# Down product of ten of the sixteen experts in three rounded passes, and a new order of pieces

### What does this kernel compute?

```python
gate = silu(einsum('ech,ehi->eci', xg, rg))      # 128 -> 512
up = einsum('ech,ehi->eci', xg, ru)
eout = einsum('eci,eih->ech', gate * up, rd)     # 512 -> 128, the down product
contrib = eout * (w * valid)[..., None]
routed = zeros_like(xf).at[dispatch.reshape(-1)].add(contrib.reshape(-1, h))
shared = silu(x @ sg) * (x @ su) @ sd
return shared + routed
```

### What was edited?

In ten experts (4, 5, 6 of layer 0 and 0 to 6 of layer 1, 40 slots) the down product is made in three rounded passes. ScalarE rounds the hidden product and the expert's down weights, DVE subtracts to get the remainders (GpSimd for the weights of four experts), and the parts lie over storage that is free at that time: the raw weight ring, `sums`, the weights themselves and the attention's tiles. In those slots the down product comes three slots after gate and up instead of two. The four tables have a new order: among other things the filler products (`warm`) are gone, and DVE's first pieces stand in another order.

```diff
...
-    (-52, "transpose", 0), (-13, "route", 0), (-11, "transpose", 1), (1, "rank", 0), (3, "route", 1),
...
-    (126, "a_out", 0), (126, "a_gram", 2), (126, "a_pv", 1), (126, "a_gq", 2), (126, "a_mix", 1), (127, "a_out", 1),
-    (127, "a_kq", 2), (127, "transpose", 4), (127, "warm", 6), (128, "route", 4), (129, "a_pv", 2), (130, "rank", 4),
...
+    (-86, "transpose", 0), (-70, "route", 0), (-54, "transpose", 1), (0, "rank", 0), (0, "transpose", 2),
+    (3, "route", 1), (7, "rank", 1), (9, "route", 2), (9, "transpose", 3), (11, "slot_map", 0), (12, "rank", 2),
...
+    (124, "a_out", 0), (125, "a_gram", 2), (125, "a_pv", 1), (126, "a_mix", 1), (126, "a_gq", 2), (126, "a_out", 1),
+    (126, "transpose", 4), (126, "a_kq", 2), (129, "route", 4), (132, "a_pv", 2), (133, "a_mix", 2),
...
+    (40, "split", 18), (44, "split", 19), (52, "round_down", 4), (66, "round_down", 5), (71, "round_down", 6),
...
+    (140, "transpose", 6), (140, "round_down", 0), (141, "a_pv", 3), (142, "a_mix", 3), (144, "gate", 4),
+    (145, "gate", 5), (148, "apply", 7), (150, "transpose", 7), (151, "gate", 6), (156, "gate", 7),
+    (161, "round_down", 1), (162, "round_down", 2), (189, "round_down", 3),
...
-    (-103, "start", 0), (-27, "ln", 0), (-25, "ln_var", 0), (-21, "ln", 1), (-19, "ln_var", 1), (-16, "apply", 0),
-    (-11, "ln", 2), (-11, "transpose", 0), (-11, "ln_var", 2), (-11, "ln", 3), (-10, "rms", 0), (-5, "rms", 1),
...
+    (-104, "ln", 0), (-57, "ln_var", 0), (-54, "start", 0), (-44, "apply", 0), (-44, "ln", 1), (-39, "ln_var", 1),
+    (-32, "transpose", 0), (-32, "rms", 0), (-30, "rms", 1), (-20, "ln", 2), (-18, "ln_var", 2), (-18, "rms", 2),
...
+    (27, "split", 13), (34, "split", 14), (39, "split", 18), (43, "split", 19), (65, "low_down", 4),
+    (76, "low_down", 5), (81, "low_down", 6), (107, "combine", 0), (109, "a_stats", 0), (110, "a_var", 0),
...
-    ("ffn_pow", 0), ("ffn_pow", 1), ("split", 0), ("ffn_pow", 2), ("ffn_rms", 0), ("split", 1), ("ffn_rms", 1),
...
+    ("ffn_pow", 0), ("ffn_pow", 1), ("split", 0), ("ffn_rms", 0), ("ffn_pow", 2), ("split", 1), ("split", 2),
...
+    ("ffn_pow", 6), ("ffn_rms", 6), ("ffn_pow", 7), ("ffn_rms", 7), ("gather", 1, 0), ("low_down", 0),
+    ("gather", 1, 1), ("gather", 1, 2), ("gather", 1, 3), ("low_down", 1), ("low_down", 2), ("gather", 1, 4),
+    ("add_outputs", 1, 0), ("gather", 1, 5), ("low_down", 3), ("gather", 1, 6), ("add_outputs", 1, 1),
...
+    first_rounded = (4, 0)
+    ROUNDED = [n for n, (u, k, tiles, ht, N) in enumerate(slots)
+               if units[u][0] == EXPERT and units[u][2] >= first_rounded[units[u][1]]
+               and units[u][2] < E - 1]
+
+    def down_step(n):
+        if n in EARLY_DOWN:
+            return n + 1
+        return n + 3 if n in ROUNDED else n + 2
...
-                early = 1 if i == E - 1 else 0
-                at(engine, 2 * (last_slot[u] + 2 - early) + 1, "out_copy", u)
-                at(engine, 2 * (last_slot[u] + 3 - early), "out_turn", u)
+                at(engine, 2 * down_step(last_slot[u]) + 1, "out_copy", u)
+                if engine == DVE:
+                    for j in range(NB):
+                        at(engine, 2 * down_step(last_slot[u]) + 2 + j, "out_turn", (u, j))
+                else:
+                    at(engine, 2 * down_step(last_slot[u]) + 2, "out_turn", u)
...
-        gram = sb("gram", [P, BPC, P])
-        gq = sb("gq", [P, BPC, P])
+        att_at = nc.sbuf_base
+        att = sb("att", [P, 5 * BPC * P])
+        gram, gq, pv, mix, zb = (att[:, i * BPC * P:(i + 1) * BPC * P].rearrange("p (b q) -> p b q", b=BPC) for i in range(5))
...
+        RH_RING = 4
+
+        def rounded_over(name, shape, offset):
+            return nc.alloc_sbuf_tensor_at(name, shape, F32R, offset=offset)
+
+        wd_hi_raw = rounded_over("wd_hi_raw", [P, RAW_RING, PIECE], raw_at)
+        wd_hi_sums = rounded_over("wd_hi_sums", [P, E // 2, HT_EXPERT * P], sums_at)
+        wd_lo = rounded_over("wd_lo", [P, HT * P], wd_at)
+        hid_hi = rounded_over("hid_hi", [P, RH_RING, CAP], xaT_at)
+        hid_lo = rounded_over("hid_lo", [P, RH_RING, CAP], att_at)
+
+        def wd_cols(e):
+            return slice((HT_SHARED + e * HT_EXPERT) * P, (HT_SHARED + (e + 1) * HT_EXPERT) * P)
+
+        def wd_hi(e):
+            return wd_hi_raw[:, e - E // 2, :] if e >= E // 2 else wd_hi_sums[:, e, :]
+
+        def hid_slot(n):
+            return ROUNDED.index(n) % RH_RING
+
+        def hid(n):
+            o = hid_slot(n) * CAP
+            return att[:, o:o + CAP]
+
+        def ring_wait(eng, n):
+
+            if n in ROUNDED:
+                i = ROUNDED.index(n)
+                free = ROUNDED[i - RH_RING] if i >= RH_RING else None
+            else:
+                free = max([m for m in range(n) if m not in ROUNDED and m % H_RING == n % H_RING], default=None)
+            if free is not None:
+                eng.wait_ge(down_done, free + 1)
...
-                pe.wait_ge(hidden_done, n + 1)
+                if n in ROUNDED:
+                    pe.wait_ge(hid_lo_done, ROUNDED.index(n) + 1)
+                else:
+                    pe.wait_ge(hidden_done, n + 1)
...
+                elif n in ROUNDED:
+                    e = units[u][2]
+                    if k == 0:
+                        pe.wait_ge(wd_lo_done[e], 1)
+                    hi, lo = wd_hi(e)[:, k * P:(k + 1) * P], wd_lo[:, ht * P:(ht + 1) * P]
+                    h_hi, h_lo = hid_hi[:, hid_slot(n), :], hid_lo[:, hid_slot(n), :]
+                    pe.matmul(psD[u % 2][:, 0:N], hi, h_hi, start=(k == 0), stop=False)
+                    pe.matmul(psD[u % 2][:, 0:N], hi, h_lo, start=False, stop=False)
+                    mm = pe.matmul(psD[u % 2][:, 0:N], lo, h_hi, start=False, stop=(k == tiles - 1))
...
-                    if half == 1 and 2 <= n < NSLOT + 2 and n - 2 not in EARLY_DOWN:
-                        down(n - 2)
-                    if half == 1 and n - 1 in EARLY_DOWN:
-                        down(n - 1)
+                    if half == 1:
+                        for m in range(max(0, n - 3), min(n, NSLOT)):
+                            if down_step(m) == n:
+                                down(m)
...
+            def round_down(e):
+
+                if e < E // 2:
+                    act.wait_ge(combined, CHUNKS - 1 + e // 2)
+                else:
+                    act.wait_ge(lo_split, PIECES - len(POOL_SPLITS))
+                    act.wait_ge(lo_split_pool, len(POOL_SPLITS))
+                act.wait_ge(down_in[1], 16)
+                act.copy(wd_hi(e), wd[:, wd_cols(e)]).then_inc(wd_hi_done[e], 1)
+
+            def round_hidden(n):
+
+                act.wait_ge(hidden_done, n + 1)
+                if units[slots[n][0]][1] == 1:
+                    act.wait_ge(attn_ps, CHUNKS)
+                ring_wait(act, n)
+                act.copy(hid_hi[:, hid_slot(n), :], hid(n)).then_inc(hid_hi_done, 1)
...
+                        round_hidden(n - 1)
...
+                ring_wait(dve, n)
...
-                    dve.tensor_tensor(Hd[:, n % H_RING, 0:N], S[:, n % 2, 0:N], psU[n % 2][:, 0:N], ALU.mult)\
-                        .then_inc(hidden_done, 1)
+                    dve.tensor_tensor(hid(n) if n in ROUNDED else Hd[:, n % H_RING, 0:N], S[:, n % 2, 0:N],
+                                      psU[n % 2][:, 0:N], ALU.mult).then_inc(hidden_done, 1)
+
+            def low_hidden(n):
+                dve.wait_ge(hid_hi_done, ROUNDED.index(n) + 1)
+                dve.tensor_tensor(hid_lo[:, hid_slot(n), :], hid(n), hid_hi[:, hid_slot(n), :].bitcast(F32), ALU.subtract)\
+                   .then_inc(hid_lo_done, 1)
+
+            def low_down(e):
+                dve.wait_ge(wd_hi_done[e], 1)
+                if e < first_rounded[0]:
+                    dve.wait_ge(down_done, last_slot[unit_of[(EXPERT, 0, e)]] + 1)
+                cols = wd_cols(e)
+                dve.tensor_tensor(wd_lo[:, cols], wd[:, cols], wd_hi(e).bitcast(F32), ALU.subtract).then_inc(wd_lo_done[e], 1)
...
+                        low_hidden(n - 1)
...
+            def low_down(e):
+                pool.wait_ge(wd_hi_done[e], 1)
+                if e < first_rounded[0]:
+                    pool.wait_ge(down_done, last_slot[unit_of[(EXPERT, 0, e)]] + 1)
+                cols = wd_cols(e)
+                pool.tensor_tensor(wd_lo[:, cols], wd[:, cols], wd_hi(e).bitcast(F32), ALU.subtract).then_inc(wd_lo_done[e], 1)
...
```

More of the change, by code:

```diff
@@ L29 @@
-    (126, "a_out", 0), (126, "a_gram", 2), (126, "a_pv", 1), (126, "a_gq", 2), (126, "a_mix", 1), (127, "a_out", 1),
-    (127, "a_kq", 2), (127, "transpose", 4), (127, "warm", 6), (128, "route", 4), (129, "a_pv", 2), (130, "rank", 4),
-    (131, "transpose", 5), (133, "a_mix", 2), (134, "a_out", 2), (135, "route", 5), (136, "a_gram", 3),
-    (136, "a_turn", 3), (137, "a_gq", 3), (137, "rank", 5), (138, "a_kq", 3), (139, "transpose", 6),
```

(113 more changed lines are left out.)

### Where does the old version spend its time?

One profiled execution on the slowest core, in us unless ns is written; L12 is line 12 of the kernel. 1 busy time (PEld: TensorE's weight loads), 2 busy tenths in 40 slices (PEclk: granted clock), 3 DMA queues, 4 the chain that ended last, 5 costly groups with the idle time before them and its releaser, 6 DMA issues.

```text
span 302.5 us, 5544 instructions
## 1 busy us (share of the span) xinstructions
PE 286.4 (95%) x1862; PEld 252.2 (83%) x1862; DVE 205.8 (68%) x749; ACT 125.6 (42%) x284; POOL 132.9 (44%) x153
## 2 busy tenths in 40 slices
PE   0698999999999999999989999999999999999996
PEld 0587888798888888899877989988898888888886
DVE  4999897586566543794879989887455556644564
ACT  2563643455444433273545374332334344433221
POOL 6792313777877753021012230201762777774000
PEclk9999999999999999999999999999999999999999
DMA  7569925385111100620000002101220111110481
GB/s 210 199 184 338 357 61 170 90 287 184 31 47 44 46 35 24 204 75 3 0 0 2 1 2 71 39 1 38 44 44 11 44 44 47 44 46 36 139 245 35
DMA packets 25935, 26.62 MB, mean 88 GB/s; under 512 B 2866, under 2 KB 19380, under 8 KB 25780
## 3 DMA queue, kind: packets, MB, share of 16 engines
q1 hardware_dynamic: 18052, 18.49, 19.1%
q0 software_dynamic: 3072, 5.31, 6.4%
q10 hardware_dynamic: 4784, 2.48, 2.8%
HBM read 16.25 MB, written 10.01 MB: 87 GB/s over the span
## 4 chain that ended last, share of the span: by engine, by line
PE 85%; DVE 9%; DMA 2%; issue 1%; POOL 1%; ACT 0%; ACTq 0%; DVEq 0%
PE psD L516 16%; PE psD L523 11%; PE psG L441 8%; PE psU L441 7%; PE psU L443 7%; PE psG L442 7%; PE psU L442 7%; PE psG L443 7%; PE psM L592 2%; PE psM L599 2%; PE psM L554 1%; PE psM L617 1%; PE psM L657 1%; DVE stat L839 1%; DMA wr<-w_router 1%
## 5 line engine op out<-in xcount | busy, mean ns | idle before, releaser
L713 ACT ACTIVATE S<-psG 128x512 f32<-128x512 f32 (+1 forms) x127 | 65.7, 517 | 126.5 <-PE psU L443 124.4
L828 DVE TENSOR_TENSOR Hd<-S,psU 128x512 f32<-128x512 f32 (+1 forms) x127 | 73.9, 582 | 51.2 <-ACT S L713 48.4
L516 PE MATMUL psD<-wd,Hd 128*128 128x128 f32 x480 | 64.6, 276 | 0.0
L516 PEld LDWEIGHTS psD<-wd,Hd 128*128 128x128 f32 x480 | 61.7, 191 | 3.5
L1173 POOL DMA_INDIRECT xg<-rows,slot_row x48 | 45.9, 956 | 29.2 <-DVE slot_row L976 15.3
L1187 POOL DMA_INDIRECT sums<-yw,home x48 | 45.9, 956 | 26.8 <-DVE yw L1017 15.2
L523 PE MATMUL psD<-Hd,wd 128*128 128x320 f32 x128 | 44.6, 432 | 0.0
L1134 POOL TENSOR_TENSOR rstd<-var_eps,mhalf 128x4 f32<-128x4 f32 x11 | 11.1, 1013 | 63.3 <-DVE var_eps L849 63.3
L441 PE MATMUL psG<-xT_hi,wgu_hi 128*128 128x512 f32 (+1 forms) x67 | 32.5, 485 | 1.2 <-DVE Hd L828 1.0
L441 PE MATMUL psG<-xgT_hi,wgu_hi 128*128 128x320 f32 x64 | 29.8, 465 | 0.3 <-DVE xgT_lo L987 0.3
L441 PE MATMUL psU<-xT_hi,wgu_hi 128*128 128x512 f32 (+1 forms) x67 | 26.1, 390 | 0.0
(11 more groups left out here) (158 smaller groups left out, 520.6 us busy)
## 6 DMA issues: line engine op xcount, KB each, us to landing
raw<-w_gate_up SPq DMA_DIRECT2D x20, 256.0 KB, 3.5
sums<-zeros SPq DMA_DIRECT2D x16, 256.0 KB, 6.9
sums<-sums SPq DMA_DIRECT2D x16, 256.0 KB, 3.2
rows<-XN ACTq DMA_DIRECT2D x8, 262.0 KB, 3.6
wd<-w_down SPq DMA_DIRECT2D x1, 2048.0 KB, 9.5
X<-x SPq DMA_DIRECT2D x3, 256.0 KB, 5.1
xg<-rows,slot_row POOLq DMA_INDIRECT x48, 2.6
sums<-yw,home POOLq DMA_INDIRECT x48, 2.2
```

The lines of the kernel that those rows point to most:

```text
L516: mm = pe.matmul((psM[0] if late else psD[u % 2])[:, tokens], Hd[:, n % H_RING, tokens], wd[:, ht * P:(ht + 1) * P], start=(k == 0 and t i ...
L713: act.activation(S[:, n % 2, 0:N], psG[n % 2][:, 0:N], ACT.Silu).then_inc(silu_done, 1)
L828: dve.tensor_tensor(Hd[:, n % H_RING, 0:N], S[:, n % 2, 0:N], psU[n % 2][:, 0:N], ALU.mult)\
```

### What were the times without the change?

| what | value |
|---|---|
| median of 3 runs | 304.97 us (304.05 to 305.12) |
| the profiled execution | 304.28 us, span 302.5 us |
| busy over the span: TensorE, DVE, GpSimd, ScalarE | 95%, 68%, 44%, 42% |
| busy from 219.5 to 263.6 us (experts of layer 1): TensorE, DVE, ScalarE, GpSimd | 44.10, 25.30, 17.30, 28.92 us |
| chain that ended last, by engine | PE 85%, DVE 9%, DMA 2% |
| first TensorE instruction | 9.26 us, after a wait for DVE |

### Did it help?

About level: a run takes 0.14% more time than it did.

| | before | after |
|---|---|---|
| median | 304.72 us (304.05 to 305.22, 20 runs) | 305.14 us (305.00 to 305.33, 20 runs) |
| profiled execution, span | 304.28 us, 302.5 us | 305.28 us, 303.5 us |
| busy 219.5 to 263.6 us: TensorE, DVE, ScalarE | 44.10, 25.30, 17.30 us | 42.33, 37.15, 25.38 us |

The ratio after to before is 1.0014, with a 95% interval of 1.0008 to 1.0020: no change that matters, a shade slower. The forecast was 301.5 us.

A forecast was written before the change was run, and what follows sets the result against it. TensorE was taken to bound the kernel where the change acts: 305.0 - 3.6 (rounded passes) - 1.0 (earlier start) + 1.2 (waits for DVE) gave about 301.5 us, with 299.0 to 304.3 holding it 8 times in 10.

The forecast's parts named there:

- Three rounded passes for one float32 product: Down product on TensorE: 0.44 us instead of about 0.53, 0.09 us for each of 40 slots, about 3.6 us off.
- Handover and waits of 1.2 us: Rounded slots: some products wait for DVE, over 90% busy in layer 1's stretch; an estimated 1.2 us taken off the gain.
- The new order gives 1 us: Kernel start: DVE's constant preparation moves behind the first normalisation statistics, so normalised rows and first weights' rounding start 1 us earlier.
- The way to the other side: Rounded slots: full DVE, late hidden products, TensorE waits 0.2 us in each of 40, about 309 us; slower by over 0.5%: 0.11.

### Why was the prediction wrong: DVE was held while GpSimd subtracted?

The measured outcome, 305.14 us where 301.5 was forecast, has one main cause: the GpSimd subtractions in the two expert stretches hold DVE, that is, a DVE instruction beside them lasts until they are done, and TensorE then waits for DVE. With six of them given to DVE, and nothing else changed, the kernel took 302.03 us: 3.1 us less (2.9 when each is set against the kernel before measured with it), although DVE then had about 4 us more to do, six subtractions of 0.69.

The start of each slot's first gate pass, as the difference to the kernel before (us, from the profiled executions), shows where the time went and came. The first hold is of DVE's 128x3 comparison beside two weight splits of GpSimd, the second of a hidden remainder beside two remainders of down weights:

| start of slot | the change | its order, no rounding | the change, six subtractions on DVE | rounding in the old order |
|---|---|---|---|---|
| 0 | -0.89 | -0.67 | -0.80 | -0.04 |
| 15 | -0.60 | -0.42 | -0.53 | -0.04 |
| 16 (first expert of layer 0) | +0.51 | +0.73 | +0.21 | +0.03 |
| 24 | +0.51 | +0.73 | +0.39 | +0.03 |
| 25 (after the first hold) | +2.39 | +2.61 | +0.40 | +0.22 |
| 48 (after layer 0's experts) | +1.66 | +2.45 | -0.20 | -0.42 |
| 84 (first expert of layer 1) | +1.45 | +2.26 | -0.39 | -0.43 |
| 92 (after the second hold) | +2.73 | +2.26 | -0.74 | -0.82 |
| 116 (after layer 1's experts) | +1.01 | +2.33 | -2.37 | -2.48 |

Between the change and the same with six subtractions on DVE, nearly all of the gain falls where the holds were: 1.9 us from slot 24 to 25 and 1.6 from slot 84 to 92, of 3.4 at slot 116.

Point by point:

- **Three rounded passes for one float32 product: right.** I forecast 0.09 us for each of 40 slots, 3.6 in all. An expert of four slots went from 6.36 us (slots 96 to 100 of the kernel before) to 5.99: 0.37 us, or 0.093 per slot, 3.7 over 40.
- **Handover and waits of 1.2 us: right in size, if nothing holds DVE, but by luck.** In the order of the kernel before, with the weights' remainders on DVE, the rounding moved the end by about 2.5 us in the profiled executions and by 2.1 between the medians (304.49 to 302.35), where 3.6 - 1.2 = 2.4 was forecast. The 1.2 was an estimate with no row behind it, and its cause was put wrongly: I blamed a full DVE, and DVE was busy 85% of that stretch in the kernel that took 302.03 us. What was lost lay at the ends of the rounded stretches: in the old order the first rounded expert of layer 1 gained 0.07 us instead of 0.37, and the unrounded expert behind the last one took 6.10 us instead of 5.86.
- **"The new order gives 1 us": this step failed.** I read only its start. The first slot does start 0.9 us earlier, but 0.6 was left at slot 15; then the first expert's rows came late (1.1 us lost at slot 16), and the pair of weight splits on GpSimd held DVE (1.9 at slot 25). With the new order and no rounding the kernel took 306.38 us against 304.50: 1.9 us slower where I had counted 1.0 faster. That is 2.9 of the 3.6 us between forecast and result. With both holds out the new order was worth 0.3 us (302.03 against 302.35 for rounding in the old order), within the spread of those runs: the 1 us was not there even then.
- **What was not in the sum: a GpSimd instruction can stretch a DVE instruction.** I had costed the remainders on GpSimd at nothing, as work of an idle engine. Two of them, back to back, made one DVE subtraction last 2.90 us instead of 0.48, and TensorE waited 1.42 us for it. On top of the new order the rounding then gave 1.2 us (306.38 to 305.14) where 2.4 was counted. (Both shortfalls together are 4.1 us; 0.5 of it is that the sum started from 305.0, where the kernel before took 304.5 beside those runs.) Putting other work between the two removed that wait, but one alone then held DVE for 1.57 us in another place; the kernel took 304.26 us.
- **The way to the other side that I named, a full DVE that costs 0.2 us in every rounded slot (309 us), did not come.** Most rounded slots ran without a wait.

The sign of all this was in the trace of the kernel before. There, too, DVE's 128x32 mask sum beside a GpSimd subtraction took 1.24 us instead of 0.18, at 16.42 us. And its pair of weight splits in the experts did no harm: DVE had nothing but products with an operand in PSUM to do then (timeline of the kernel before):

```profile
74.76 2.54 POOL L1161 TENSOR_TENSOR wgu_lo<-raw,wgu_hi 128x512 fp32r<-128x512 f32 x2
...
75.18 0.49 DVE L828 TENSOR_TENSOR Hd<-S,psU 128x320 f32<-128x320 f32 x1 [0.93 <-ACT S L713]
...
76.46 0.86 DVE L1017 TENSOR_SCALAR yw<-psM,wsl 128x128 f32<-128x128 f32 x3 [0.79 <-PE psM L599]
...
77.25 0.47 DVE L828 TENSOR_TENSOR Hd<-S,psU 128x320 f32<-128x320 f32 x1
...
```

The Trainium skill has the rule: "SBUF — State Buffer", section "SBUF: two separate sides", says that DVE and GpSimd share a pair of SBUF ports as an exclusive lock, taken by whichever starts first, and that it concerns DVE instructions in a 2-port mode or, against a GpSimd instruction that reads SBUF, with two SBUF inputs. The traces agree on which instructions are stretched: the subtraction has two inputs in SBUF, the products from PSUM kept their 0.49 us, and so did DVE's statistics with one SBUF input (0.28 us each at 16.59 us in the changed kernel). The comparison has one SBUF input; no run here shows whether it ran in a 2-port mode. That the first to start wins, the recorded starts bear out only in part (GpSimd's recorded spans are rough): DVE's 2.90 us record begins 0.02 us ahead of GpSimd's, and the 2.30 us of a DVE weight split, with the pair in layer 0 taken apart, 0.46 us ahead; yet at 26.25 us of the kernel before a DVE split 0.24 us ahead kept its 0.68 us, and GpSimd's took 1.59 instead of 1.28.

What stays open: why the first expert's rows landed later (TensorE waited 1.53 us for them instead of 0.41). GpSimd issued the gather 0.6 us earlier than before, and the weight loads stand in another order beside them; no run changed that alone. It is also open why some holds last over two GpSimd subtractions and others end with one.

### What carries over to other kernels?

Work on an engine that seems idle is not free if it stretches the instructions of a busy one: before moving an elementwise piece to GpSimd, look at what DVE does in that stretch. Here DVE's subtractions with both operands in SBUF were stretched, and products with one operand in PSUM were not. In a trace, compare the longest record of a group with its median: 2,900 against 484 ns for the hidden remainders names the culprit faster than busy shares, which count the held time as work. Cost a new order of pieces over its whole length, not at the place where its gain is seen; a run with the order alone would have split this change at once.
